# One-head attention of a fused block kernel: scores from one projection by Wq Wk^T

### Which function is being tuned?

```python
cond = jnp.concatenate([t, c], axis=-1) @ Wc + bc
a1, g1, be1, a2, g2, be2 = jnp.split(cond[:, None, :], 6, axis=-1)
h = _layernorm(x, ln1_g, ln1_b) * (1.0 + g1) + be1
Q = h @ Wq + bq
K = h @ Wk + bk
V = h @ Wv + bv
scores = jnp.einsum('bsd,btd->bst', Q, K) / jnp.sqrt(jnp.float32(dim))
attn = jax.nn.softmax(scores, axis=-1) @ V
x = x + a1 * attn
```

### What does the change do?

q k^T = (h Wq + bq)(h Wk + bk)^T is rewritten. A term that is the same for a whole row of scores does not alter their softmax in exact arithmetic, yet all terms are kept here. In stages 0 and 1 the kernel transposes Wq and Wk on the chip, multiplies them to Wq Wk^T, makes the vectors Wk bq and Wq bk and the number bq bk, and stores product and vector to a scratch in DRAM, from which stage 6's weights are loaded in place of Wq and Wk. In stage 6 one projection by the product, plus Wk bq, is split and multiplied with the rows themselves, whose parts exist already. The term of Wq bk comes as an extra column of v's projection (258 columns in place of 256) and enters in the maximum that is subtracted.

```diff
-        6: [(t["L3_cond_Wq"], "w1", 0, 0), (t["L3_cond_Wk"], "w1", 0, 256), (t["L3_cond_Wv"], "w1", 0, 512)],
+        6: [(t["L3_cond_Wv"], "w1", 0, 0), (None, "w1", 0, 256)],
+    UPAD = 8
+    QK_COLS = UPAD + D
+    qk_scratch = nc.dram_tensor("qk_scratch", (D, QK_COLS), F32).ap()
...
+        STEPS += [("qk", kind, 0, 0) for kind in ("Tq", "Tk", "product", "columns")]
...
+        def qk_step_tensor(pe, what):
+            B = C_BANK
+            if what in ("Tq", "Tk"):
...
+                for e in range(DC):
+                    for d in range(DC):
+                        last = pe.transpose(B[:, e * D + d * P:e * D + (d + 1) * P], w[:, d, e * P:(e + 1) * P], ident[:, :])
+                return last
+            qT, kT = wqkT
+            if what == "product":
+                for d in range(DC):
+                    for e in range(DC):
+                        last = pe.matmul(B[:, d * D:(d + 1) * D], qT[:, e, d * P:(d + 1) * P], kT[:, e, :],
+                                         start=e == 0, stop=e == DC - 1, skip_group_check=True)
+                return last
...
+            for w, cols in ((kT, BQ), (qT, BK)):
+                for d in range(DC):
+                    for e in range(DC):
+                        last = pe.matmul(B[:, at:at + 1], w[:, e, d * P:(d + 1) * P], vecs[:, cols[e]:cols[e] + 1],
...
+                        if p == 1 and first:
+                            cond_tensor(eng, 2 * GROUPS + c)
...
             dve.wait_ge(max_ready, b + 1)
+            dve.wait_ge(rowc_ready, b + 1)
+            dve.scalar_tensor_tensor(smax[0][:, :], smax[0][:, :], -SCALE1, rowc[:, :], ALU.mult, ALU.subtract
+                                     ).then_inc(max_full, 1)
+            dve.wait_ge(max_full, b + 1)
             dve.wait_ge(exp_ready, n - 1)
-            dve.tensor_scalar(nmax[0][:, 0:TPB], smax[0][:, :], -SCALE1, None, ALU.mult).then_inc(nmax_ready, 1)
+            dve.tensor_tensor(nmax[0][:, 0:TPB], smax[0][:, :], rowc[:, :], ALU.add).then_inc(nmax_ready, 1)
...
-                    last = split3(pe, VB[:, r * D:(r + 1) * D], [a[:, c, r * P:(r + 1) * P] for a in a1[j]],
-                                  [v[:, c, 2 * D:3 * D] for v in w], c == 0, c == DC - 1)
+                    last = split3(pe, s_banks[:, r, 0:D + 2], [a[:, c, r * P:(r + 1) * P] for a in a1[j]],
+                                  [v[:, c, 0:D + 2] for v in w], c == 0, c == DC - 1)
...
-        def sh_scores(pe, b):
+        def sh_scores(pe, b, j):
...
-                                  [m[:, c * SEQ:(c + 1) * SEQ] for m in kk1], c == 0, c == DC - 1)
+                                  [a[:, c, :] for a in a1[j]], c == 0, c == DC - 1)
...
         def sh_v_lo(dve, b, j):
             dve.wait_ge(v_hi, b + 1)
-            dve.tensor_tensor(vv1[j][1], VB[:, :], vv1[j][0].bitcast(F32), ALU.subtract).then_inc(v_lo, 1)
+            if b:
+                dve.wait_ge(nmax_ready, H0 + b)
+            dve.tensor_scalar(rowc[:, :], RB, qkc[:, DC:DC + 1], SCALE1, ALU.add, ALU.mult).then_inc(rowc_ready, 1)
+            dve.tensor_tensor(halves(vv1[j][1]), VB, halves(vv1[j][0]).bitcast(F32), ALU.subtract).then_inc(v_lo, 1)
...
                 if left >= 1:
-                    sh_qk(eng, b + 1, n, 0)
-                    sh_qk(eng, b + 1, n, 1)
+                    sh_q(eng, b + 1, n)
...
+            for w, name in zip(wqk, ("L3_cond_Wq", "L3_cond_Wk")):
+                sp.dma_start(w[:, :, :], t[name].rearrange("(k p) m -> p k m", p=P)).then_inc(qk_loaded, 16)
```

More of the change, by code:

```diff
@@ L57, in bass_cond_blocks @@
         5: two("L2_cond_ff_w1", "L2_cond_ff_w2"),
-        6: [(t["L3_cond_Wq"], "w1", 0, 0), (t["L3_cond_Wk"], "w1", 0, 256), (t["L3_cond_Wv"], "w1", 0, 512)],
+        6: [(t["L3_cond_Wv"], "w1", 0, 0), (None, "w1", 0, 256)],
         7: two("L3_cond_W1", "L3_cond_W2"),
     }
-    W1_COLS = {**HID, 2: 3 * INNER, 6: 3 * D}
+    UPAD = 8
+    QK_COLS = UPAD + D
+    qk_scratch = nc.dram_tensor("qk_scratch", (D, QK_COLS), F32).ap()
+    PARTS[6][1] = (qk_scratch, *PARTS[6][1][1:])
+    W1_COLS = {**HID, 2: 3 * INNER, 6: D + QK_COLS}
     W2_CHUNKS = {**{p: h // P for p, h in HID.items()}, 2: INNER // P, 6: 0}
@@ L121, in bass_cond_blocks @@
         spacer = sb("spacer", [P, 8])
+        qkc = sb("qkc", [P, DC + 1])
+        rowc = sb("rowc", [P, TPB])
         stats = [sb(f"stats{j}", [P, TPB, 6]) for j in range(GB)]
@@ L148, in bass_cond_blocks @@
         gates = sb("gates", [P, 2 * GB, 2 * D], scope=ffn)
+        wqk = [sb(f"w{n}", [P, DC, D], scope=ffn) for n in "qk"]
+        wqkT = [sb(f"wT{n}", [P, DC, D], scope=ffn) for n in "qk"]
+        qkm = sb("qkm", [P, DC, QK_COLS], scope=ffn)
         ffn.close()
@@ L237, in bass_cond_blocks @@
         aupd_ready = sem("aupd_ready"); ax_new = sem("ax_new"); agate_loaded = [sem(f"agate_loaded{i}") for i in range(2)]
-        b_q = sem("b_q"); b_k = sem("b_k"); b_v = sem("b_v")
-        q_hi = sem("q_hi"); q_lo = sem("q_lo"); k_hi = sem("k_hi"); k_lo = sem("k_lo")
+        b_q = sem("b_q"); b_v = sem("b_v"); q_hi = sem("q_hi"); q_lo = sem("q_lo"); rowc_ready = sem("rowc_ready")
+        max_full = sem("max_full"); qk_loaded = sem("qk_loaded"); qkm_stored = sem("qkm_stored")
         ENGINES = 4
@@ L258, in after_ff @@
                 eng.wait_ge(x_new, GB * GROUP_BASE[p])
+            if name in ("scalar", "vector", "gpsimd") and p == L1_ATTN:
+                eng.wait_ge(qkm_stored, 16)
         def after_ff_values(act, p):
@@ L271, in after_attention @@
                     eng.wait_ge(q_lo, BATCH)
-                    eng.wait_ge(k_lo, BATCH)
                     eng.wait_ge(v_lo, BATCH)
@@ L311, in weights_load @@
                     sp.wait_ge(w_lo, SLICE_BASE[p] + s)
+                if p == L3_ATTN and s == 0:
+                    sp.wait_ge(qkm_stored, 16)
                 for src, st, _, _ in slice_views(p, s):
@@ L462, in c_bank @@
             return (C_BANK, bank[0], bank[1])[k] if k < FIRST - 1 else C_BANK
+        BQ, BK = ([BIAS_AT[L3_ATTN] + n * DC + c for c in range(DC)] for n in range(2))
+        def qk_step_tensor(pe, what):
+            B = C_BANK
+            if what in ("Tq", "Tk"):
+                if what == "Tq":
+                    pe.wait_ge(qk_loaded, 32)
+                w = wqk["Tq Tk".split().index(what)]
+                for e in range(DC):
[9 more added lines that the diff above has]
+                return last
+            at = 0
+            for w, cols in ((kT, BQ), (qT, BK)):
+                for d in range(DC):
+                    for e in range(DC):
+                        last = pe.matmul(B[:, at:at + 1], w[:, e, d * P:(d + 1) * P], vecs[:, cols[e]:cols[e] + 1],
+                                         start=e == 0, stop=e == DC - 1, skip_group_check=True)
+                    at += 1
+            for e in range(DC):
+                last = pe.matmul(B[:, at:at + 1], vecs[:, BQ[e]:BQ[e] + 1].to_broadcast([P, P]), vecs[:, BK[e]:BK[e] + 1],
+                                 start=e == 0, stop=e == DC - 1, skip_group_check=True)
+            return last
@@ new lines, in qk_step_vector @@
+        def qk_step_vector(dve, what):
+            B = C_BANK
+            if what in ("Tq", "Tk"):
+                w = wqkT["Tq Tk".split().index(what)]
+                return dve.tensor_copy(w[:, :, :], B[:, :].rearrange("p (e d) -> p e d", e=DC))
+            if what == "product":
+                return dve.tensor_copy(qkm[:, :, UPAD:], B[:, :].rearrange("p (d m) -> p d m", d=DC))
+            dve.tensor_copy(qkc[:, 0:DC], B[:, 0:DC])
+            dve.tensor_copy(qkc[:, DC:DC + 1], B[:, 2 * DC:2 * DC + 1])
+            return dve.tensor_copy(qkm[:, :, 0:UPAD], B[:, DC:2 * DC].unsqueeze(2).to_broadcast([P, DC, UPAD]))
@@ L464, in cond_step_tensor, with qkm_store @@
+        def qkm_store(sp):
+            sp.wait_ge(c_done, len(STEPS))
+            sp.dma_start(qk_scratch.rearrange("(k p) m -> p k m", p=P), qkm[:, :, :]).then_inc(qkm_stored, 16)
         def cond_step_tensor(pe, k):
@@ L478, in cond_step_tensor @@
                                      start=c == 0, stop=c == kcs[m] - 1)
+            elif kind == "qk":
+                last = qk_step_tensor(pe, m)
             else:
@@ L506, in cond_step_vector @@
                                   ).then_inc(c_done, 1)
+                return
+            if kind == "qk":
+                qk_step_vector(dve, m).then_inc(c_done, 1)
                 return
@@ L826, in body @@
                             cond_vector(eng, C * g + c)
+                        if p == 1 and first:
+                            cond_vector(eng, 2 * GROUPS + c)
                 if name == "vector":
@@ L877, in body @@
                         cond_sync(eng, g)
+                    if p == 1 and first:
+                        qkm_store(eng)
                     if p == L3_FF:
@@ L1404, in mh_phase @@
                     body(eng, b, j)
-        QB, KB, VB, S1, O1, PT1 = bank[0], bank[1], bank[2], bank[3], bank[5], bank[4]
```

(64 more changed lines are left out.)

### Where does the old version spend its time?

The page is one execution under the profiler, slowest core; times in us unless marked ns, Lnnn a source line. Parts: engine busy times, 40 slices in busy tenths (PEclk is TensorE's granted clock), DMA queues, the critical chain, the costliest instruction groups (busy, mean ns, idle before and its releaser), DMA issues.

```text
span 1752.5 us, 37390 instructions
## 1 busy us (share of the span) xinstructions
PE 1626.4 (93%) x13251; PEld 1458.4 (83%) x13251; DVE 1294.3 (74%) x2766; ACT 1179.8 (67%) x2896; POOL 1093.6 (62%) x1261
## 2 busy tenths in 40 slices
PE   4888998999999999999999789999999999989997
PEld 2557878888888888888888779999888889989997
DVE  3767768989898888888888745556788778864442
ACT  2545657777787777787777655556676667666663
POOL 1555667888888888888888622333555568842223
PEclk7999999999999999999999899999999999999999
DMA  8213310000000000000000011111122112221111
GB/s 306 61 49 86 88 42 11 11 10 11 11 7 6 11 10 11 11 11 11 10 11 10 1 32 30 31 31 32 48 57 58 45 27 46 47 52 37 37 49 48
DMA packets 110973, 65.93 MB, mean 38 GB/s; under 512 B 81530, under 2 KB 92788, under 8 KB 110788
## 3 DMA queue, kind: packets, MB, share of 16 engines
q1 hardware_dynamic: 110788, 63.54, 13.3%
HBM read 59.06 MB, written 4.46 MB: 36 GB/s over the span
## 4 chain that ended last, share of the span: by engine, by line
PE 64%; DVE 13%; issue 8%; POOL 6%; ACT 2%; DMA 0%; DVEq 0%; POOLq 0%; SPq 0%; ACTq 0%
PE bank L289 14%; PE bank L290 13%; PE bank L291 13%; POOL prob L1083 5%; PE s_banks L289 4%; PE bank L1105 4%; DVE ptlo L1120 4%; PE s_banks L290 4%; PE s_banks L291 4%; PE s_banks L1028 4%; PE bank L1131 3%; DVE of L1157 2%; PE bank L417 2%; DVE xn L376 2%; DVE oThi L1161 1%
## 5 line engine op out<-in xcount | busy, mean ns | idle before, releaser
L1083 POOL TENSOR_SCALAR prob<-prob,rinv 128x256 f32<-128x256 f32 x508 | 465.8, 935 | 117.0 <-DVE rinv L1064 117.0
L1055 ACT ACTIVATE prob<-s_banks,nmax 128x256 f32<-128x256 f32 x512 | 236.6, 475 | 17.4 <-DVE nmax L1045 17.4
L289 PE MATMUL bank<-WBhi,hl 128*128 128x256 f32 x768 | 219.0, 285 | 6.2 <-DVE upd L647 5.3
L290 PE MATMUL bank<-WBlo,hh 128*128 128x256 f32 x768 | 217.7, 283 | 0.0
L291 PE MATMUL bank<-WBhi,hh 128*128 128x256 f32 x768 | 215.5, 281 | 0.0
L1115 ACT ACTIVATE pthi<-bank 128x512 fp32r<-128x512 f32 x256 | 139.2, 596 | 100.9 <-PE bank L1105 98.8
L1045 DVE TENSOR_REDUCE nmax<-s_banks 128x4 f32<-128x1024 f32 x128 | 156.0, 1219 | 62.6 <-issue 61.9
L610 ACT ACTIVATE hh<-bank,vecs 128x512 fp32r<-128x512 f32 x120 | 82.9, 691 | 155.7 <-PE bank L291 155.7
L430 ACT ACTIVATE nThi<-bank,mod 128x256 fp32r<-128x256 f32 x192 | 110.5, 575 | 104.9 <-issue 75.7
L289 PE MATMUL bank<-aThi,WAlo 128*128 128x256 f32 x576 | 175.4, 304 | 0.6 <-DVE aTlo L438 0.2
L1120 DVE TENSOR_TENSOR ptlo<-bank,pthi 128x512 fp32r<-128x512 f32 x256 | 164.9, 686 | 4.0
(11 more groups left out here) (185 smaller groups left out, 5546.5 us busy)
## 6 DMA issues: line engine op xcount, KB each, us to landing
gates<-gate_scratch SPq DMA_DIRECT2D x96, 256.0 KB, 3.6
agate<-gate_scratch SPq DMA_DIRECT2D x32, 256.0 KB, 3.6
stage<-in_L_cond_W SPq DMA_DIRECT2D x64, 64.0 KB, 2.3
out<-x SPq DMA_DIRECT2D x16, 256.0 KB, 2.2
adaw<-in_L_cond_Wc SPq DMA_DIRECT2D x1, 3072.0 KB, 17.7
stage<-in_L_cond_W_qkv SPq DMA_DIRECT2D x8, 384.0 KB, 3.4
x<-in_x SPq DMA_DIRECT2D x1, 2560.0 KB, 16.6
stage<-in_L_cond_ff_w SPq DMA_DIRECT2D x32, 64.0 KB, 2.2
```

What stands on the lines that cost most here:

```text
L289: pe.matmul(dst, lhs[1], rhs[0], start=start, stop=False, skip_group_check=True)
L290: pe.matmul(dst, lhs[0], rhs[1], start=False, stop=False, skip_group_check=True)
L1055: last = act.activation(prob[h % 4][:, q, :], SB_[h % 2][:, q * SEQ:(q + 1) * SEQ], ACT.Exp, bias=of_head(nmax, h)[:, q:q + 1], accum_out= ...
L1083: last = pool.tensor_scalar(prob[h % 4][:, q, :], prob[h % 4][:, q, :], of_head(rinv, h)[:, q:q + 1], None, ALU.mult)
```

### How long did it take before?

| what | value |
| --- | --- |
| time, median of three runs | 1747.81 us |
| span of the profiled execution (its time without the profiler is not listed) | 1752.5 us |
| TensorE (PE) busy | 1626.4 us, 93% |
| its weight loads (PEld) | 1458.4 us, 83% |
| VectorE (DVE) busy | 1294.3 us, 74% |
| ScalarE (ACT) busy | 1179.8 us, 67% |
| GpSimd (POOL) busy | 1093.6 us, 62% |
| chain that ended last, share of PE | 64% |

### What happened to the run time?

Run time stayed within half a per cent, down by 0.41%.

The changed kernel takes 1743.23 us (median of 13 runs, 1739.27 to 1745.07) against 1750.94 us (13 runs) of the kernel before measured beside it. The ratio is 0.9959 (95% interval 0.9948 to 0.9971): about 7 us, 0.41%, faster.

A forecast was written before the change was run, and what follows sets the result against it. TensorE paces stage 6, with the softmax chain and GpSimd's work limiting the new turn to near 7.5 us. A 15 us gain (13 on 15 turns, 2 in the first batch) less 5 us for the making gives 1738 us, range 1727 to 1749.

The forecast's parts named there:

- TensorE sets the pace of the one-head attention and k's twelve matmuls are 1.4 us of each turn: Stage 6: TensorE paces the 8.36 us turn; without k's twelve it needs 1.4 us less, about 22 us over 16 batches.
- the chain from the scores to the scaled softmax weights: Stage 6, VectorE and ScalarE: 3.45 us with 1.06 us of slack; TensorE would wait some 0.6 us a turn there.
- one more small operation of 0.25 us after the maximum: Stage 6: the new maximum adds one dependent small operation, about 0.25 us, to the softmax chain.
- GpSimd's own work puts the turn near 7.5 us: Stage 6: GpSimd waits 1.05 us a turn, so its work is about 7.3 us; both limits put the turn near 7.5.
- The gain in the attention: Stage 6: 0.85 us on 15 turns, 13 us, plus about 2 us in the first batch: 15 us.
- the stretch from the stage's first row statistics to the first maximum: Stage 6, first batch: k there has nothing to hide behind, so about 2 us are gained.
- The making: Stages 0 and 1: product's matmuls, eight transposes, one-column matmuls and waits for VectorE's copy cost an estimated 5 us.
- fourteen matmuls of one column: Stages 0 and 1: counted among the steps of making the product, within the 5 us estimate.
- all of the matmul time coming back: Stage 6, favourable case: all the matmul time comes back, giving 1728 us; faster by over 0.3% had chance 0.66.
- The way in which it could have become slower: New steps hold TensorE 10 us, stage 6's turn stays 8.1 us: about 1754 us; slower by over 0.3% had chance 0.09.
- the product's four of 256 columns: Stages 0 and 1: four float32 matmuls take 1 to 1.5 us, judged from twelve of 512 columns in 7.53 us.

### Why was the prediction right, and what in it was off?

The forecast was 1738 us from 1747.81, 10 us faster; measured are 7 us faster (ratio 0.9959), on the forecast's side and within its range of 1727 to 1749. The mechanism held; that the sum came out near is partly luck, since two of its terms were too large and offset each other.

**The main cause, that TensorE sets the pace of the one-head attention and k's twelve matmuls are 1.4 us of each turn: right.** Putting only those matmuls back, as a second run of the one projection, without any of k's ScalarE and VectorE work, took the ratio to the kernel before from 0.9959 to 1.0017, and the turn from 7.60 to 8.45 us. That is the whole gain and a little more; the kernel still pays for making the product, 1.75 us.

**That almost half of these 1.4 us would be lost to the chain from the scores to the scaled softmax weights: right, and for a reason that was half wrong.** TensorE waits 0.70 us a turn there; 0.6 was forecast. The forecast laid it to TensorE's earlier arrival and to one more small operation of 0.25 us after the maximum. The two operations that now stand there take 0.16 us each, and the one that they replace had taken 0.33 (that one was itself held by GpSimd: 0.17 us when it started with GpSimd idle, 0.28 to 1.05 in the 14 of 16 turns when it did not), so the exponentials start only 0.04 us later after the maximum than before (1.12 against 1.08 us). The rest of the 0.59 us by which the chain grew, 0.55 us, is the pair of casts, of the next stage's weights, that stand in VectorE's queue ahead of the inverse of the softmax sum: 0.90 us together against 0.35. A cast that started while GpSimd ran an instruction lasted until that instruction had ended, 0.74 to 1.15 us in place of 0.21. Before, GpSimd was waiting for the casts when they came, so they never met; in the shorter turn the first cast of each pair comes while GpSimd still adds the residual.

Three runs bear this out. With GpSimd's residual operations cut to half of the columns, the casts took 0.21 us again and the kernel 0.993 of the time before, though VectorE's queue was the same. With the casts moved to ScalarE and the row maximum put into PSUM, so that neither was held, it was 0.9903, with GpSimd's work unchanged. With the casts moved alone it was only 0.994, because another small operation, with both of its inputs in SBUF, was then held for 0.65 us in place of 0.16 by a GpSimd addition. So the loss is for the most part contention between VectorE and GpSimd, and it moves when the order is shifted: in the run with both moves it had passed to VectorE's half of the scaling, 0.35 us when free, 0.78 in the median and up to 1.46 there. That run brought the turn from 7.60 to 7.27 us, where TensorE's own work is 7.0. How much of that is due to the shorter queue of VectorE, which no longer has the casts' 0.35 us, was not measured apart.

The Trainium skill states this rule: "SBUF — State Buffer", section "Who interferes with whom", has it that VectorE in a two-port mode, which a cast or a `tensor_scalar` between SBUF tiles may enter, and GpSimd hold a shared pair of ports one at a time, each for a whole instruction, and that a VectorE instruction with two SBUF inputs contends with a GpSimd instruction that reads SBUF. The trace agrees: 0.21 us against 0.74 and more for the cast, 0.35 against up to 1.46 for the scaling, which is a `tensor_scalar`, and 0.65 against 0.17 us for the small operation with both inputs in SBUF and with one in PSUM.

**That GpSimd's own work puts the turn near 7.5 us: too high, as it turned out.** The forecast took GpSimd's 13.7 us of waiting off the old turn and had 7.3 us of work left. In the run with the casts moved and the maximum in PSUM, where GpSimd does the same work, the turns average 7.27 us and the shortest take 7.00. TensorE's weight loads wait there for GpSimd's normalized rows (1.7 us in all, in 4 turns), and more for the scaled softmax weights (3.8 us, in 7). So GpSimd's own work is not what the changed kernel runs against, and whether it would be the next limit is not shown.

**The sum: two terms too large, in opposite directions.** The gain in the attention was put at 15 us. Against a kernel that has the product's making but the old attention, the 15 turns give 9.9 us (123.9 to 114.0; 0.66 a turn, where 0.85 was forecast) and the stretch from the stage's first row statistics to the first maximum 0.7 (18.9 to 18.2), where 2 was forecast. Some 1.0 us goes back at the end: the next stage's first matmul, which waits for the low parts of its weights from GpSimd, starts 10.7 us after the last maximum, against 9.7. The making was put at 5 us; alone it costs 1.75 us (ratio 1.001, interval 0.9999 to 1.0021), since much of its 6.1 us on TensorE fill idle time of the second feed-forward stage, where TensorE had waited 5.4 us for VectorE and now waits 0.3 us; the granted clock of that stretch, 1.00 in place of 0.97 in one profile of each, may have helped. Together that is 9.9 + 0.7 - 1.0 - 1.75 = 7.9 us, near the 7.2 us measured. What the remaining 0.7 us is has not been settled; it is within the intervals.

Two numbers of the forecast do not come out of its own terms. It counted fourteen matmuls of one column in the making, where the code has ten; and for all of the matmul time coming back it gave 1728 us, where 1.4 us on 15 turns, 2 in the first batch and 5 for the making give about 1730.

**The way in which it could have become slower**, the new steps holding up TensorE for 10 us and the turn staying at 8.1, was far off in both parts: the making cost 1.75 us, and the turn fell to 7.60.

### What carries over to other kernels?

Taking work off the engine that sets the pace is worth its full time only until the next chain is reached, so read the slack of that chain in the trace (here 1.06 us for 1.4 us taken) and what a shorter turn makes simultaneous. An engine that pauses in each turn may be what keeps another engine's operations short; when the pause goes, look for VectorE instructions that have grown to the end of a GpSimd instruction, and move those from the chain, to ScalarE or to a tile in PSUM; then look again, since here another operation was held after each move. Work that is done once can cost less than its own durations sum to where the engine that it needs is waiting (here 1.75 us for 6.1).

### What did the runs show of the hardware?

That an operation on two columns can take 0.16 us or 1.03 us by what GpSimd is doing (the maximum's follower, with the casts moved) was not expected, nor that keeping its input in PSUM is enough to hold it at 0.17 us, though GpSimd was running an instruction at 14 of its 16 starts. Fp32r matmuls of 258 columns came every 0.12 us, as those of 256 do. And float32 matmuls appear as two records each: the product's four of 256 columns took 1.99 us in 8 records, where the forecast had 1 to 1.5 us, since it took the twelve records of six matmuls of 512 columns (7.53 us) for twelve.
